# A layer's step from attention to feed-forward: the first group's turned rows by one f32 activation each, its gathers earlier

## The chip, the cores and the metric

One Trainium2 chip, of which the kernel uses one core. The core has five engines that run their own instruction streams, in order, and wait for each other by semaphores: TensorE (PE: matrix products and transposes; PEld is its weight load), VectorE (DVE), ScalarE (ACT), GpSimd (POOL) and SyncE (SP, which here only issues transfers). The metric is the device time of one execution in microseconds; a change of about 0.5% can be told from none.

## The reference, cut to what matters

```python
def _forward(x, Wq, Wk, Wv, Wo, bo, ln1_g, ln1_b, W1, b1, W2, b2, ln2_g, ln2_b):
    for i in range(DEPTH):                       # 4 layers, 3125 tokens of 256
        h = _layernorm(x, ln1_g[i], ln1_b[i])
        x = x + _linear_attn(h, Wq[i], Wk[i], Wv[i], Wo[i], bo[i])
        h = _layernorm(x, ln2_g[i], ln2_b[i])
        x = x + (jax.nn.gelu(h @ W1[i] + b1[i], approximate=False) @ W2[i] + b2[i])
    return x
...
agg = jax.ops.segment_sum(h[src], dst, num_segments=N)   # 50000 edges, of the graph layer
...
x = x + _L0_gnn_ref(xn, edge_index, ...) + _L0_mix_ref(xn[None], ...)[0]
x = x + _L0_ffn_ref(_layernorm(x, axis=-1)[None], ...)[0]   # 8 experts
```

The attention is linear: the softmax of k runs over all tokens, so the context matrix of a layer is known only when all tokens have been through k, q and v. Everything is f32, and each f32 operand of a large product is held as two f16 halves.

## The kernel before

The 3125 tokens are 25 tiles of 125 rows; five tiles are a group (625 rows), and there are five groups. A layer has an attention phase and a feed-forward phase, each a loop over the five groups. In a feed-forward step of group g TensorE runs, in this order: the first feed-forward product of g (`ff1`, eight chunks of 128 columns of the hidden layer, each in two parts of 375 and 250 rows into the PSUM tensor FFP), between its chunks six aggregates of the graph layer (`aggregate`), the attention output of group g+1, the second product of g (`ff2`), and among these the transposes of the second norm of group g+1 (`turn(U2, ...)`). Nothing stands ahead of group 0, so its attention output, norm and transposes run alone at the joint between attention and feed-forward, once a layer.

A norm goes so: VectorE takes moments (`moments`), GpSimd makes a scale of them (`rstd`: instruction VE, then RS), VectorE normalises five tiles into H2 (the tensor QS), TensorE turns them into PSUM (PT, two banks) in three steps of two, two and one tiles (PAIRS: 250, 250, 125 rows of each of two chunks), ScalarE scales and shifts them twice (`ln_hi`), once to the f16 half in FT and once in f32 in place in PT, and VectorE subtracts (`ln_lo`) to the low half in FT. Pairs 0 and 2 share a bank, so the turn of pair 2 waits until pair 0 has been subtracted. `ff1` waits for the low halves of all three pairs (semaphore U2.lo).

The aggregates need edge rows gathered from HBM: a slot holds 512 of them, gathered by four GpSimd instructions (`gathers`, L447) into KV, after SyncE has loaded the index list of the slot (IDXR) and the slot's aggregate of the group before is done. A group has six slots (RING). In a layer's attention phase GpSimd also scales q (`phase_a`: QN, L462) once VectorE has the row sums (RINV), and splits weights. Of group 0's six slots two are gathered at the end of the layer before, and four at the joint, two ahead of the scales and two behind.

The order on each engine is that of the code, written by hand; SyncE's transfers queue in its own order.

Of the kernel before, what the change touches and what calls it, by code (L numbers as in the profile page):

```python
# [23 lines left out]
ALU = mybir.AluOpType  # L24
ACT = mybir.ActivationFunctionType
# [7 lines left out]
GT = TT * TG  # L33
NG = N // GT
NT = N // TT
KC = D // P
# [11 lines left out]
RING = 6  # L48
EXTRA = UNITS - L * NG * RING
# [21 lines left out]
def build(nc, a):  # L71
    ctx = ExitStack()
    with ctx:
# [19 lines left out]
        H2 = QS  # L93
# [32 lines left out]
        V = KV[:TT, V0:V0 + TG * D].bitcast(F16).rearrange("p (s n) -> p s n", s=2)  # L126
        KE = hid32[:, 0:KC * GT].rearrange("p (c n) -> p c n", c=KC)
# [87 lines left out]
        names = """edge_consts dst_float list_step bn_step xn_hl_hi xn_hl_lo xn_stored z_init ctx_scl fac ctx_turned k_sum consts consts0 prm0_loaded prm_loaded wa_loaded wa_used wa_step wa_split wb_loaded wb_used wb_split k_mm k_max v_hi q_max qv_mm qv_evac q_exp q_sum q_rinv q_norm q_turned q_hi q_lo ke ke_turned kt_hi kt_lo ctx_zero ctx_mm ctx_acc ctx_lo bo_loaded bo_up m_mm m_sum m_hi m_lo ao_mm ao_evac f1_mm g_hi g_lo f2_mm f2_evac eps_ready out_stored held dst_loaded cnt cnt_mm g_list list_ready consts1 bias_step oh_loc oh_done agg_mm agg_add gw_loaded zs z_turned zt t_mm t_evac t_stat bn_mv bn_b xhl_loaded xhl_used th_relu th_hi th_lo y_mm y_evac y_stat r_relu r_turned x1 x_in_loaded x_in_used x_plus mw_loaded mw_used mw_split rw_lo x_tok log_mm log rt comb cbg cb_turned ct cb_mm cb_add e1_mm eg_hi eg_lo e2_mm e_out""".split()  # L215
# [143 lines left out]
        def _(pool):  # L359
# [80 lines left out]
            def gathers(n, slots):  # L440

                for r in slots:
                    pool.wait_ge(idx_loaded[r], 16 * n + 16)

                    hold(pool, S["agg_mm"], n * RING + r + 1)
                    for c in range(EC):
                        pool.indirect_dma_start(  # L447
                            out=GAT[:, r, c, :], out_offset=None, in_=a["xn_hl"],
                            in_offset=bass.IndirectOffsetOnAxis(ap=IDXR[:, r, 2 * c:2 * c + 1].bitcast(U32), axis=0))\
                            .then_inc(gathered[r], 16)  # L450
# [3 lines left out]
            with pool.Fori(0, L) as l:  # L454
# [16 lines left out]
                with pool.Fori(1, NG) as g:  # L471
                    phase_a(g)

                gathers(l * NG, range(EXTRA, 4))
                rstd(U2, l * NG)
                gathers(l * NG, range(4, RING))
# [54 lines left out]
        def _(pe):  # L531
# [109 lines left out]
            def ff1(l, g, n, free):  # L641

                pe.wait_ge(U2.lo, 3 * n + 4)
                for m in range(FC):
                    if m >= 2:

                        pe.wait_ge(S["g_lo"], 16 * n + 2 * m - 2 + 1)
                    for p, (off, w) in enumerate(PARTS):
                        mm3(FFP[:, 2 * (m % 2) + p, :w],
                            lambda x, k: WBs[:, x, W10 + k * FF + m * P:W10 + k * FF + (m + 1) * P],  # L650
                            lambda y, k: ft(y, k, g * GT + off, w), KC).then_inc(S["f1_mm"], 1)
                    u = m - 1
                    if 0 <= u < RING:

                        aggregate(n, u, free if u < 2 else (S["agg_add"], n * RING + u))
# [34 lines left out]
            with pe.Fori(0, L) as l:  # L690
# [67 lines left out]
                turn(U2, n0, H2, {0: (U1.lo, 3 * (n0 + NG) + 1), 2: (U2.lo, 3 * n0 + 2)})  # L758
# [184 lines left out]
        def _(act):  # L943
# [19 lines left out]

            act.wait_ge(S["prm0_loaded"], 48)
# [114 lines left out]
            with act.Fori(0, L) as l:  # L1079
# [10 lines left out]
                ln_hi(U2, n0, 0, PRM[:, 4:6], PRM[:, 6:8])  # L1090
# [134 lines left out]
        def _(v):  # L1225
# [369 lines left out]
            with v.Fori(0, L) as l:  # L1595
# [37 lines left out]
                ln_lo(U2, n0, 0)  # L1633
# [133 lines left out]
            n = 6  # L1767
# [157 lines left out]
```

## Time and profile before

| | us |
|---|---|
| median of 3 runs (lowest, highest) | 1807.98 (1807.32, 1813.56) |
| the profiled execution | 1806.72 |
| its span in the trace | 1805.0 |
| TensorE busy | 1523.2 |
| VectorE busy | 1227.3 |
| ScalarE busy | 971.4 |
| GpSimd busy | 718.1 |

The span runs from the first to the last instruction; 1.7 us lie around it. Sums are made on the profiled execution, which is 1.3 us below the median of the runs. In the rows below, times are from the span's start, and a row of the timeline may merge several instructions (x4).

### The profile page before, as it was taken

How to read it: one execution, taken by the hardware profiler on the slowest of the kernel's cores; microseconds unless marked ns; L12 is line 12 of the kernel's file. 1: busy time of each engine (PE TensorE's matmuls, PEld its weight loads, DVE VectorE, ACT ScalarE, POOL GpSimd, SP SyncE). 2: the span in 40 equal slices, each digit the busy share in tenths (PEclk: the TensorE clock that was granted, in tenths of full speed). 3: DMA queues.
4: the chain of work that ended last, by engine and by line, in shares of the span. 5: the costliest groups of instructions: out<-in, count | busy, mean ns of one | idle time of the engine just before them, and what ended most of it. 6: DMA issues, size and time to landing. Idle time of an engine off the chain costs nothing.

```text
span 1805.0 us, 41000 instructions
## 1 busy us (share of the span) xinstructions
PE 1523.2 (84%) x11587; PEld 1243.2 (69%) x11587; DVE 1227.3 (68%) x3646; ACT 971.4 (54%) x2287; POOL 718.1 (40%) x805
## 2 busy tenths in 40 slices
PE   0486899979599998959999887999898678999998
PEld 0265788866488876648888565887765566777777
DVE  6888677759677766967775796776554575555555
ACT  6664566645456664545665454555547533454444
POOL 4334666603656651356764236665431130000000
PEclk9999899999899999989999997999998758999999
DMA  5211332310133320023332012388722110000000
GB/s 118 77 31 47 86 85 80 87 27 28 55 82 85 87 78 16 28 61 88 93 87 71 12 33 68 85 76 73 71 72 63 58 57 1 15 0 14 14 15 15
DMA packets 66827, 101.14 MB, mean 56 GB/s; under 512 B 28284, under 2 KB 47762, under 8 KB 66706
## 3 DMA queue, kind: packets, MB, share of 16 engines
q0 software_dynamic: 23424, 63.99, 16.8%
q1 hardware_dynamic: 43282, 35.69, 7.6%
q8 instruction: 57, 0.93, 0.2%
q14 instruction: 64, 0.52, 0.1%
HBM read 93.24 MB, written 6.40 MB: 55 GB/s over the span
## 4 chain that ended last, share of the span: by engine, by line
PE 62%; DVE 14%; ACT 11%; issue 8%; POOL 3%; DVEq 1%; DMA 1%; ACTq 0%; SPq 0%; POOLq 0%
PE FFP L561 25%; PE TM L561 21%; PE TM L637 6%; ACT PT L961 3%; ACT FT L959 3%; PE FFP L790 2%; POOL KV L447 2%; PE PT L711 2%; PE PT L553 2%; DVE X L1509 1%; ACT HID L1023 1%; DVE ST L1514 1%; DVE HID L1415 1%; PE TM L882 1%; PE PT L613 1%
## 5 line engine op out<-in xcount | busy, mean ns | idle before, releaser
L447 POOL DMA_INDIRECT KV<-xn_hl,IDXR x488 | 470.6, 964 | 258.9 <-issue 135.5
L561 PE MATMUL FFP<-FT,WBs 128*128 (+2 forms) x1920 | 288.2, 302 | 18.5 <-DVE FT L1256 16.5
L561 PE MATMUL TM<-WBs,HID 128*125 128x256 f16 x2400 | 282.7, 276 | 11.9 <-DVE X L1509 11.8
L561 PEld LDWEIGHTS TM<-WBs,HID 128*125 128x125 f16 x2400 | 269.7, 139 | 16.4 <-issue 13.7
L561 PEld LDWEIGHTS FFP<-FT,WBs 128*128 128x128 f16 x1920 | 189.2, 99 | 96.6 <-issue 14.3
L959 ACT ACTIVATE FT<-PT,PRM 128x250 f32 (+3 forms) x240 | 133.2, 555 | 208.5 <-PE PT L553 208.5
L1072 ACT ACTIVATE HID<-FFP,PRM 128x375 f16<-128x375 f32 x320 | 168.2, 526 | 135.2 <-PE FFP L561 135.2
L1529 DVE TENSOR_TENSOR HID<-FFP,HID 128x375 f16<-128x375 f32 x320 | 147.4, 480 | 49.1 <-ACT FFP L1074 48.5
L1202 ACT ACTIVATE HID<-FFP,EB 128x375 f16<-128x375 f32 (+1 forms) x160 | 83.7, 523 | 150.6 <-PE FFP L561 150.6
L561 PE MATMUL TM<-KV,HID 128*125 128x256 f16 (+1 forms) x1200 | 154.6, 277 | 5.9 <-DVE X L1840 3.8
L1074 ACT ACTIVATE FFP<-FFP,PRM 128x375 f32<-128x375 f32 x320 | 159.5, 498 | 0.0
L561 PE MATMUL TM<-WAs,FT 128*125 128x512 f16 x600 | 143.7, 381 | 12.8 <-DVE QS L1460 12.2
L561 PEld LDWEIGHTS TM<-KV,HID 128*125 128x125 f16 x1200 | 133.3, 137 | 19.6 <-DVE X L1818 11.7
L561 PE MATMUL FFP<-FT,KV 128*128 (+2 forms) x960 | 145.7, 303 | 0.3 <-issue 0.3
L462 POOL TENSOR_TENSOR QN<-QS,RINV 125x256 f32<-125x256 f32 x100 | 59.0, 615 | 213.3 <-DVE RINV L1472 213.3
L1509 DVE SCALAR_TENSOR_TENSOR X<-TM,X 125x256 f32 (+1 forms) x200 | 83.2, 418 | 76.1 <-PE TM L583 62.3
L1818 DVE SCALAR_TENSOR_TENSOR X<-TM,Z,X 125x256 f32 (+1 forms) x200 | 92.7, 478 | 60.6 <-PE TM L561 60.5
L637 PE MATMUL TM<-KV,OH 128*125 128x256 f16 x976 | 126.7, 273 | 1.6 <-DVE OH L1392 1.6
L961 ACT ACTIVATE PT<-PT,PRM 128x250 f32<-128x250 f32 (+1 forms) x240 | 127.5, 531 | 0.0
L1256 DVE TENSOR_TENSOR FT<-PT,FT 128x500 f32 (+1 forms) x132 | 77.7, 589 | 72.2 <-ACT PT L961 71.6
L561 PEld LDWEIGHTS FFP<-FT,KV 128*128 128x128 f16 (+1 forms) x960 | 94.2, 99 | 40.9 <-issue 7.3
L1809 DVE TENSOR_TENSOR HID<-FFP,HID 128x375 f16<-128x375 f32 (+1 forms) x160 | 72.9, 477 | 69.0 <-ACT FFP L1204 68.5
(226 smaller groups left out, 2641.4 us busy)
## 6 DMA issues: line engine op xcount, KB each, us to landing
STB<-in_wb SPq DMA_DIRECT2D x20, 410.0 KB, 3.5
KV<-xn_hl,IDXR POOLq DMA_INDIRECT x488
STA<-in_wa SPq DMA_DIRECT2D x25, 205.0 KB, 2.9
WBs<-in_mw SPq DMA_DIRECT2D x5, 819.5 KB, 4.3
X<-in_x SPq DMA_DIRECT2D x5, 560.0 KB
xn_hl<-KV SPq DMA_DIRECT2D x5, 560.0 KB
QS<-in_x SPq DMA_DIRECT2D x5, 560.0 KB
out<-X SPq DMA_DIRECT2D x5, 560.0 KB
```

What stands on the lines that cost most here:

```text
L447: pool.indirect_dma_start(out=GAT[:, r, c, :], out_offset=None, in_=a["xn_hl"], in_offset=bass.IndirectOffsetOnAxis(ap=IDXR[:, r, 2 * c:2 ...
L561: last = pe.matmul(out, lhs(x, k), rhs(y, k), start=(k == 0 and s == 0), stop=(not more and k == chunks - 1 and s == len(PASSES) - 1))
L637: last = pe.matmul(TM[:TT, u % 2, :D], OH[:, u, c, :], GAT[:, u, c, s * D:(s + 1) * D], start=(c == 0 and s == 0), stop=(c == EC - 1 and s ...
L959: act.activation(ft(0, c, g * GT + off, w), ps, ACT.Identity, bias=bias[:, c:c + 1], scale=scale[:, c:c + 1]).then_inc(U.hi, 1)
L961: act.activation(ps, ps, ACT.Identity, bias=bias[:, c:c + 1], scale=scale[:, c:c + 1]).then_inc(U.hi, 1)
L1072: act.activation(HID[:, 0, m, off:off + w], ps, ACT.Gelu, bias=PRM[:, 8 + m:9 + m], scale=1 / W_UP).then_inc(S["g_hi"], 1)
L1074: act.activation(ps, ps, ACT.Gelu, bias=PRM[:, 8 + m:9 + m], scale=1 / W_UP).then_inc(S["g_hi"], 1)
L1202: act.activation(HID[:, 0, 2 * q + m, off:off + w], ps, ACT.Gelu, bias=EB1[:, ds(e * KC + m, 1)], scale=1 / W_UP).then_inc(S["eg_hi"], 1)
L1256: v.tensor_tensor(FT[:, 1, :, ds(g * GT + off, w)], PT[:, i % 2, 0:500].rearrange("p (c w) -> p c w", c=KC)[:, :, :w], FT[:, 0, :, ds(g * ...
L1509: v.scalar_tensor_tensor(x, TM[:TT, j % 2, :D], scale, x, ALU.mult, ALU.add).then_inc(evac, 1)
L1529: v.tensor_tensor(HID[:, 1, m, off:off + w], FFP[:, 2 * (m % 2) + p, :w], HID[:, 0, m, off:off + w], ALU.subtract).then_inc(S["g_lo"], 1)
L1818: v.scalar_tensor_tensor(xt_, TM[:TT, j % 2, :D], CB[:, :, :].rearrange("p t e -> p (t e)")[:, ds(g * (TG * E) + e + j * E, 1)], xt_, ALU. ...
```

## The change

Three edits. At the joint, ScalarE runs one f32 activation for each chunk of a pair into LNF, a piece of SBUF that held attention's exponentials (the tensor HID), six in place of twelve; VectorE casts each pair to the f16 half in FT and subtracts, both from SBUF. The turn of pair 2 waits for the activations of pair 0. The wait of `ff1` is split, in every group: its first part (375 rows) waits for pairs 0 and 1, its second for pair 2. And the four slots that GpSimd gathered at the joint are gathered in attention, one ahead of each of groups 1 to 4, whose loop is written out.

```diff
+        LNF = hid32[:, 0:KC * GT]
...
-                with pool.Fori(1, NG) as g:
+                for g in range(1, NG):
+                    if EXTRA + g - 1 < RING:
+                        gathers(l * NG, (EXTRA + g - 1,))
                     phase_a(g)
-
-                gathers(l * NG, range(EXTRA, 4))
                 rstd(U2, l * NG)
-                gathers(l * NG, range(4, RING))
...
             def ff1(l, g, n, free):
-                pe.wait_ge(U2.lo, 3 * n + 4)
                 for m in range(FC):
...
                     for p, (off, w) in enumerate(PARTS):
+                        if m == 0:
+                            pe.wait_ge(U2.lo, 3 * n + 3 + p)
...
-                turn(U2, n0, H2, {0: (U1.lo, 3 * (n0 + NG) + 1), 2: (U2.lo, 3 * n0 + 2)})
+                turn(U2, n0, H2, {0: (U1.lo, 3 * (n0 + NG) + 1), 2: (U2.hi, 12 * n0 + 4)})
...
+            def ln_first(U, u, scale, bias):
+
+                for i, (off, w) in enumerate(PAIRS):
+                    act.wait_ge(U.turned, 3 * u + i + 2)
+                    for c in range(KC):
+                        act.activation(LNF[:, KC * off + c * w:KC * off + (c + 1) * w], PT[:, i % 2, c * 250:c * 250 + w],
+                                       ACT.Identity, bias=bias[:, c:c + 1], scale=scale[:, c:c + 1]).then_inc(U.hi, 2)
...
-                ln_hi(U2, n0, 0, PRM[:, 4:6], PRM[:, 6:8])
+                ln_first(U2, n0, PRM[:, 4:6], PRM[:, 6:8])
...
-                ln_lo(U2, n0, 0)
+
+                def first_hi(i):
+                    off, w = PAIRS[i]
+                    v.wait_ge(U2.hi, 12 * n0 + 4 * (i + 1))
+                    v.tensor_copy(FT[:, 0, :, off:off + w], LNF[:, KC * off:KC * (off + w)].rearrange("p (c w) -> p c w", c=KC))\
+                        .then_inc(S["ln_first"], 1)
+
+                def first_lo(i):
+                    off, w = PAIRS[i]
+                    v.wait_ge(S["ln_first"], 3 * l + i + 1)
+                    v.tensor_tensor(FT[:, 1, :, off:off + w], LNF[:, KC * off:KC * (off + w)].rearrange("p (c w) -> p c w", c=KC),
+                                    FT[:, 0, :, off:off + w], ALU.subtract).then_inc(U2.lo, 1)
+
+                for i in range(3):
+                    first_hi(i)
+                    first_lo(i)
```

GpSimd at the joint, before: from the last weight split of attention (WBs) over the loop's end to the scales (VE, RS), KV being the gathered rows.

```order
L428 TENSOR_TENSOR WBs<-STB,WBs 128x820
L233 REGISTER_ALU
L471 REGISTER_ALU [waits wb_split]
L471 COMPARE_AND_BRANCH
L443 ISA
L233 ISA [waits idx_loaded2]
L447 DMA KV<-xn_hl,IDXR 128x512 [waits agg_mm]
L447 DMA KV<-xn_hl,IDXR 128x512 x3
L233 REGISTER_ALU [waits idx_loaded3]
...
L368 TENSOR_SCALAR VE<-MV 125x5 [waits ln2_moments]
L370 TENSOR_TENSOR RS<-VE,EXPO 125x5 [waits ln2_scales]
L233 REGISTER_ALU [waits idx_loaded4]
```

GpSimd after the change: ahead of group 4's scaling of q, and from there to the scales.

```order
L234 REGISTER_ALU [waits wb_split,idx_loaded5]
L448 DMA KV<-xn_hl,IDXR 128x512 [waits agg_mm]
L448 DMA KV<-xn_hl,IDXR 128x512 x3
L460 ISA
L462 ISA [waits q_turned]
L463 TENSOR_TENSOR QN<-QS,RINV 125x256 [waits q_rinv] x3
L462 REGISTER_ALU
...
L429 TENSOR_TENSOR WBs<-STB,WBs 128x820
L234 REGISTER_ALU
L234 REGISTER_ALU [waits wb_split]
L369 TENSOR_SCALAR VE<-MV 125x5 [waits ln2_moments]
L371 TENSOR_TENSOR RS<-VE,EXPO 125x5 [waits ln2_scales]
```

Nothing but the wait for the moments stands between the last weight split and the scales now; one slot's four gathers stand ahead of each of groups 1 to 4.

VectorE at the joint, from the normalised tiles (QS) to the first subtraction of the hidden layer (HID<-FFP), before:

```order
L1249 TENSOR_SCALAR QS<-X,MV,RS 125x256 x4
L1255 ISA
L1256 TENSOR_TENSOR FT<-PT,FT 128x2x250 [waits ln2_hi]
...
L1255 REGISTER_ALU
L1256 TENSOR_TENSOR FT<-PT,FT 128x2x125 [waits ln2_hi]
L1528 ISA
L1529 TENSOR_TENSOR HID<-FFP,HID 128x375 [waits g_hi]
```

and after:

```order
L1258 TENSOR_SCALAR QS<-X,MV,RS 125x256 x4
L1645 ISA
L1646 CAST FT<-HID 128x2x250 [waits ln2_hi]
L1652 TENSOR_TENSOR FT<-HID,FT 128x2x250 [waits ln_first]
...
L1645 REGISTER_ALU
L1646 CAST FT<-HID 128x2x125 [waits ln2_hi]
L1652 TENSOR_TENSOR FT<-HID,FT 128x2x125 [waits ln_first]
L1537 ISA
L1538 TENSOR_TENSOR HID<-FFP,HID 128x375 [waits g_hi]
```

Three casts come to VectorE, and its subtractions read LNF (HID) in place of PT.

TensorE at the joint, from the turn of pair 2 (PT) to the first product (FFP), before:

```order
L550 REGISTER_ALU [waits ln2_h]
L553 MATMUL PT<-IDF,QS 128x125 [waits ln2_lo]
L553 MATMUL PT<-IDF,QS 128x125
L561 MATMUL FFP<-FT,WBs 128x375 [waits ln2_lo]
L561 MATMUL FFP<-FT,WBs 128x375 x5
L561 MATMUL FFP<-FT,WBs 128x250 x6
```

and after:

```order
L550 ISA [waits ln2_h]
L553 MATMUL PT<-IDF,QS 128x125 [waits ln2_hi]
L553 MATMUL PT<-IDF,QS 128x125
L649 REGISTER_ALU
L561 MATMUL FFP<-FT,WBs 128x375 [waits ln2_lo]
L561 MATMUL FFP<-FT,WBs 128x375 x5
L561 MATMUL FFP<-FT,WBs 128x250 [waits ln2_lo]
L561 MATMUL FFP<-FT,WBs 128x250 x5
```

The turn waits for activations, and the six products of 250 columns have the second wait to themselves.

## Rows read from the trace of the kernel before

**Rows 1.** The page, chain of work that ended last: shares by engine.

```profile
PE 62%; DVE 14%; ACT 11%; issue 8%; POOL 3%; DVEq 1%; DMA 1%; ACTq 0%; SPq 0%; POOLq 0%
```

**Rows 2.** Timeline, TensorE, joint of layer 1: start, us, what, [idle before <-releaser].

```profile
476.56 3.64 PE L561 MATMUL TM<-M,FT 128*125 128x256 f16 x30 [1.99 <-DVE M L1623]
...
487.96 1.93 PE L553 MATMUL PT<-IDF,QS 125*128 125x125 f32 x8 [7.75 <-DVE QS L1249]
...
494.67 5.33 PE L561 MATMUL FFP<-FT,WBs 128*128 128x375 f16 x24 [2.25 <-DVE FT L1256]
```

**Rows 3.** Timeline, VectorE, joints of layers 0, 1 and 3: moments and normalising.

```profile
176.44 0.45 DVE L1519 BATCH_NORM_AGGREGATE MV<-ST 125x2 f32<-125x6 f32 x5
...
180.50 1.87 DVE L1249 TENSOR_SCALAR QS<-X,MV,RS 125x256 f32<-125x256 f32 x5 [2.59 <-POOL RS L370]
...
481.47 0.45 DVE L1519 BATCH_NORM_AGGREGATE MV<-ST 125x2 f32<-125x6 f32 x5
...
487.17 1.88 DVE L1249 TENSOR_SCALAR QS<-X,MV,RS 125x256 f32<-125x256 f32 x5 [4.13 <-POOL RS L370]
...
1099.34 0.45 DVE L1519 BATCH_NORM_AGGREGATE MV<-ST 125x2 f32<-125x6 f32 x5
...
1101.67 1.87 DVE L1249 TENSOR_SCALAR QS<-X,MV,RS 125x256 f32<-125x256 f32 x5 [0.86 <-POOL RS L370]
```

**Rows 4.** Timeline, GpSimd, joint of layer 1.

```profile
475.64 1.07 POOL L447 DMA_INDIRECT KV<-xn_hl,IDXR  x1 [1.27 <-issue]
...
485.56 0.20 POOL L368 TENSOR_SCALAR VE<-MV 125x5 f32<-125x5 f32 x1
```

**Rows 5.** Timeline, GpSimd, joint of layer 3.

```profile
1099.99 0.20 POOL L368 TENSOR_SCALAR VE<-MV 125x5 f32<-125x5 f32 x1 [0.74 <-DVE MV L1519]
```

**Rows 6.** Timeline, ScalarE, joint of layer 1: the first and third activations.

```profile
489.09 0.56 ACT L959 ACTIVATE FT<-PT,PRM 128x250 f16<-128x250 f32 x1 [13.04 <-PE PT L553]
...
489.99 0.56 ACT L959 ACTIVATE FT<-PT,PRM 128x250 f16<-128x250 f32 x1
```

**Rows 7.** The page, costliest groups: busy, mean ns of one, idle before, releaser.

```profile
L561 PE MATMUL FFP<-FT,WBs 128*128 (+2 forms) x1920 | 288.2, 302 | 18.5 <-DVE FT L1256 16.5
```

**Rows 8.** One line's instructions, the gathers: ns min/median/max, first and last start.

```profile
L447 POOL DMA_INDIRECT KV<-xn_hl,IDXR x488: 942/949/1233, 83.3 to 1300.1; - x163
```

**Rows 9.** Timeline, GpSimd, attention of layer 1, groups 1 and 2.

```profile
422.09 1.76 POOL L462 TENSOR_TENSOR QN<-QS,RINV 125x256 f32<-125x256 f32 x3 [7.72 <-DVE RINV L1472]
...
437.29 1.76 POOL L462 TENSOR_TENSOR QN<-QS,RINV 125x256 f32<-125x256 f32 x3 [8.75 <-DVE RINV L1472]
```

**Rows 10.** Timeline, SyncE: the index lists of layer 1's group 0.

```profile
374.99 4.40 SPq L297 DMA_DIRECT2D IDXR<-in_edges  x4
```

**Rows 11.** VectorE, single lines and a group kept by shape: subtraction, copy, cast.

```profile
L1256 DVE TENSOR_TENSOR FT<-PT,FT 128x500 f16<-128x500 f32 x40 | 27.1, 679 | 38.9 <-ACT PT L961 38.6 <-DVEq L1374 0.3
...
L1652 DVE COPY H<-Z x4: 810/828/2800, 1321.3 to 1349.5; 125x1280 f32 x4
...
L1363 DVE CAST HID<-HID x1: 281/281/281, 53.1 to 53.1; 8x256 f16<-8x256 f32 x1
```

**Rows 12.** Timeline, TensorE and VectorE, start of layer 3's group 3.

```profile
1229.59 0.27 PE L583 MATMUL TM<-BIAS,SEL 128*125 128x256 f16 x1
1229.70 3.37 PE L561 MATMUL FFP<-FT,WBs 128*128 x24
...
1235.34 0.87 DVE L1529 TENSOR_TENSOR HID<-FFP,HID 128x375 f16<-128x375 f32 x2
...
1236.26 1.77 PE L561 MATMUL FFP<-FT,WBs 128*128 x12
```

**Rows 13.** Timeline, TensorE, later in layer 3's group 3.

```profile
1245.84 2.97 PE L561 MATMUL FFP<-FT,WBs 128*128 x12 [1.98 <-DVE HID L1529]
```

**Rows 14.** Busy by stretch: us, five engines busy (x), TensorE's clock, DMA.

```profile
485.00:487.00 2.00, 0.00 (x0) 0.00 (x0) 0.00 (x0) 0.00 (x0) 1.84 (x3) 0.51 0.42 123
...
499.00:501.00 2.00, 2.00 (x19) 1.74 (x17) 1.70 (x7) 1.60 (x4) 0.00 (x0) 1.00 0.00 0
```

More of the change, by code:

```diff
@@ L213, in build @@
         UX, U1, U2, U3 = Unit("x"), Unit("1"), Unit("2"), Unit("3")
-        names = """edge_consts dst_float list_step bn_step xn_hl_hi xn_hl_lo xn_stored z_init ctx_scl fac ctx_turned k_sum consts consts0 prm0_loaded prm_loaded wa_loaded wa_used wa_step wa_split wb_loaded wb_used wb_split k_mm k_max v_hi q_max qv_mm qv_evac q_exp q_sum q_rinv q_norm q_turned q_hi q_lo ke ke_turned kt_hi kt_lo ctx_zero ctx_mm ctx_acc ctx_lo bo_loaded bo_up m_mm m_sum m_hi m_lo ao_mm ao_evac f1_mm g_hi g_lo f2_mm f2_evac eps_ready out_stored held dst_loaded cnt cnt_mm g_list list_ready consts1 bias_step oh_loc oh_done agg_mm agg_add gw_loaded zs z_turned zt t_mm t_evac t_stat bn_mv bn_b xhl_loaded xhl_used th_relu th_hi th_lo y_mm y_evac y_stat r_relu r_turned x1 x_in_loaded x_in_used x_plus mw_loaded mw_used mw_split rw_lo x_tok log_mm log rt comb cbg cb_turned ct cb_mm cb_add e1_mm eg_hi eg_lo e2_mm e_out""".split()
+        names = """edge_consts dst_float list_step bn_step xn_hl_hi xn_hl_lo xn_stored z_init ctx_scl fac ctx_turned k_sum consts consts0 prm0_loaded prm_loaded wa_loaded wa_used wa_step wa_split wb_loaded wb_used wb_split k_mm k_max v_hi q_max qv_mm qv_evac q_exp q_sum q_rinv q_norm q_turned q_hi q_lo ke ke_turned kt_hi kt_lo ctx_zero ctx_mm ctx_acc ctx_lo bo_loaded bo_up ln_first m_mm m_sum m_hi m_lo ao_mm ao_evac f1_mm g_hi g_lo f2_mm f2_evac eps_ready out_stored held dst_loaded cnt cnt_mm g_list list_ready consts1 bias_step oh_loc oh_done agg_mm agg_add gw_loaded zs z_turned zt t_mm t_evac t_stat bn_mv bn_b xhl_loaded xhl_used th_relu th_hi th_lo y_mm y_evac y_stat r_relu r_turned x1 x_in_loaded x_in_used x_plus mw_loaded mw_used mw_split rw_lo x_tok log_mm log rt comb cbg cb_turned ct cb_mm cb_add e1_mm eg_hi eg_lo e2_mm e_out""".split()
         S = {n: sem(n) for n in names}
```

## The prediction

> **What bounds the kernel now.** I read the page first: the chain of work that ended last is 62% TensorE, 14% VectorE, 11% ScalarE [rows 1]. Inside a layer TensorE is the bound nearly everywhere; it stands still only at a few joints. The joint between attention and feed-forward is the longest, so I read it next on the timeline of layer 1, engine by engine. TensorE ends its attention products at 480.2, starts to turn the first group at 487.96, and starts the first feed-forward product at 494.67 [rows 2]: 14.5 us, of which it works under 3. Two chains fill this time.
>
> The first is the second norm's scale. VectorE has the moments at 481.92 (481.47 and 0.45), and normalises only at 487.17 [rows 3]. GpSimd should turn moments into scales at once, but it is in order and stands in eight gathers that began at 475.64; its first scale instruction starts at 485.56 [rows 4]. Layer 3 shows the price without that queue: there the moments come last, GpSimd waits for them, and normalising starts 1.88 us after they end (1099.79 to 1101.67) [rows 3, 5].
>
> The second is from the turned rows to the first product. At T = 489.09, 0.02 after the first pair of tiles is turned, ScalarE begins. It runs twelve activations, two per chunk, at about 0.45 us a start (two from 489.09 to 489.99) [rows 6]; VectorE's subtraction for a pair waits for four of them, the third pair's turn waits for the first subtraction, and the product waits for all three: 494.67 - 489.09 = 5.58 us [rows 2, 6]. The other three layers repeat it within 0.01.
>
> Then I looked where else the first product of a group waits for these rows. The grouped line of those products has 16.5 us of waiting for VectorE's subtraction in FT [rows 7]. The four joints are 4 x 2.25 = 9.0 of it [rows 2]; 7.5 is left; on the timeline it lies in 14 of the 16 later groups, 0.54 each on the mean, with the third pair as the last to come.
>
> **The change part by part.** The sum is made against the profiled execution, 1806.7 us, of which the span is 1805.0; the 1.7 around it stays. The median of the runs shown is 1.3 above, 1808.0.
>
> *Gathers.* Sixteen gather instructions a layer move from around the scales into GpSimd's idle time in attention, four ahead of each of groups 1 to 4, with their data transfers. They take 0.95 us each [rows 8], with 0.3 between, 5.0 for four. The idle time ahead of group 1 is 7.72 us, ahead of the other three 8.75 [rows 9], so 2.7 to 3.7 us is over. Before a gather after other work there can be another 1.3 us (the row at 475.64 has 1.27 of idle put to nothing else [rows 4]); 1.4 is left even then, and I cost the move at nothing there. If that cover went, TensorE would wait for the q rows that GpSimd scales behind the gathers. Their index lists are loaded from 374.99 on, some 40 us ahead [rows 10]; all aggregates of the group before are done by then. What it gives: normalising at 1.88 us after the moments in every layer. Layer 0 needs 3.61 now (176.89 to 180.50), layer 1 5.25 [rows 3], layer 2 repeats layer 1 with 5.22, layer 3 needs 1.88. Gains 1.73 + 3.37 + 3.34 + 0 = **8.4 us**. The gathers that stood behind the scales are needed later than they come now and give nothing.
>
> *Turned rows of the first group.* Six activations go; six f32 ones write SBUF, at the same 0.45 a start. VectorE gets three casts, and its subtractions read SBUF. Working from T: the first pair's second activation ends at T + 1.0, the cast starts at T + 1.05. A cast of 2 x 250 f32 to f16 isn't in the trace. One bound is a pass at one element a cycle, as the subtraction of the same shape, 0.68 us. The other is two a cycle: the copy of 1280 f32 within SBUF takes 0.83, where a subtraction of 500 takes 0.68, and a cast of 256 takes 0.28 [rows 11]; both fit 0.15 us and a nanosecond for each 1.92 elements, which gives 0.41 for 500. I take 0.41, as the nearest rows are of the same kind. Cast, 0.04 for its own signal, subtraction 0.68: T + 2.18. The second pair (activations done at T + 1.9) starts as the first one's last instruction drains, T + 2.1, cast and subtraction end at T + 3.2, product at T + 3.3. The third pair's turn now waits for activations alone (T + 1.0), its activations end at T + 2.7, and its subtraction at about T + 3.9. The second part of the first product comes after six products of 375 columns, at least 1.0 us (24 of both widths take 5.33 here), so at T + 4.3 at the earliest: no wait. The load of the gelu table, which follows ScalarE's last activation, moves forward with it. Gain 5.6 - 3.3 = 2.3 us (2.32 before rounding) in each of four layers, **9.3 us**; with casts at one element a cycle, 2 x 0.27 less each, 7.1. The copy's slowest instance is 2.80 us, beside a GpSimd instruction [rows 11]; behind the scales GpSimd now waits for index lists that come only after the group's aggregates, so this cover holds.
>
> *The split wait.* The changed wait stands in the function that every group uses, so it also acts on the 14 later groups: their first 375 columns start when the second pair is ready, which is long before. How a group runs without that wait is shown by layer 3's group 3: its first product starts at 1229.70, as the one before it still drains (1229.59 + 0.27), 0.16 ahead of its end [rows 12]. So each of the 14 gains its wait and 0.16: 7.5 + 2.2 = 9.7 us. Two things speak for less. In layer 3's group 3 VectorE ends what TensorE needs next at 1236.21 and TensorE starts on it at 1236.26 [rows 12]: 0.05 to spare, so where VectorE's tail of the group before is later, it takes some back. And later in that group TensorE waits 1.98 us for VectorE in the midst of its products, as no other group of the kernel does [rows 13]; two of the 14 waits lie ahead of it in the same layer, and if what is late there does not move with TensorE, their time is waited there instead. I leave out these two (a seventh), take **8.3 us**, and keep 5 and 9.7 as bounds.
>
> *TensorE's clock.* At the joint the granted clock falls to 0.50 (half, 1.2 GHz) after TensorE has been idle from 480.2, at 485 to 487, and is at 1.00 (2.4 GHz) again at 499 to 501, four microseconds into the products [rows 14]. The first 24 products take 5.33 us for it; at full clock the same 24 take 3.37 (the later row [rows 12]). After the change the idle time before the turn is 4.4 us in place of 7.7, and the products start sooner behind the turn. If the clock held, each layer would gain 2.0 more (8 in all); if it came back later by 2 us, each would lose 1.0 (4 in all). I see no reason for either end and take 0.
>
> Sum: 8.4 + 9.3 + 8.3 = 26.0; 1806.7 - 26.0 = 1780.7, **1781 us**.
>
> **A rule that speaks against it.** In the trace the gathers take 942 to 1233 ns whatever VectorE does beside them [rows 8]. The Trainium skill, "SBUF — State Buffer", section "Who interferes with whom", says that GpSimd and VectorE share a pair of ports that an instruction holds whole, and that a VectorE copy or cast in its two-port mode keeps GpSimd from writing the descriptors of its own DMAs. By it the gathers would run longer in attention, where VectorE is busier; the sum stays 1781 as long as a gap of four gathers isn't held up by more than 2.7 us, and beyond that the time is rival 4's. The copy of 2.80 us [rows 11] is such a hold-up in the other direction, behind GpSimd.
>
> **The rivals.** (1) *The split wait moves to VectorE*: the 14 later groups gain nothing, as the next product waits for the halves of the activations instead. The margin of 0.05 us speaks for it, the undelayed group 3 against it. 1780.7 + 8.3 = 1789. Chance 0.14. (2) *The clock comes back later* by up to 3 us at each joint, or falls elsewhere as everything moves: 4 x 1.5 = 6, 1787. Chance 0.09. (3) *Casts at one element a cycle or held up*: 2.2 less, 1783. Chance 0.06. (4) *Slower: the gathers overrun their gaps in attention.* GpSimd then scales q late, and TensorE's turn of q, in the same phase, waits. With margins of 2.7 and 3.7 us, sixteen groups in all, each microsecond beyond them costs up to 16; the 26 of gain are gone at 1.6 beyond, so when four gathers take about 9 to 10 us in place of 5.0. Against it: the narrow spread of 488 gathers, and that VectorE's work in those gaps reads PSUM. At 2 us beyond, 1813. Chance 0.03. (5) *It doesn't do what it says*: the joints shorten, but the time is waited again later, as in layer 3's group 3, 1803. Chance 0.04.
>
> **How the numbers follow.** Forecast 0.64. Range: below, all terms at their better bounds, 1806.7 - 8.4 - 9.3 - 9.7 - 4 (half of the clock's gain) = 1775; above, 8.4 + 7.1 + 5, with 3 lost on the clock, 1789, and rivals 1 to 3 lie within; the measured median may stand 1.3 above its profile, so 1774 to 1791. About 0.5% (9 us) is what a measurement can tell from no change: faster is the forecast and rivals 1 to 3, 0.93; same rival 5, 0.04; slower rival 4, 0.03.
>
> **What the profile after would show.** GpSimd's scales within 0.3 us of the moments in all layers; four gathers ahead of groups 1 to 4 and q scaled at the same distance as now; 3.3 us from the first turned pair to the first product, with casts of 0.41; and no waiting for FT in later groups, so that each of these is 0.5 to 1 us shorter. I am wrong if the cast takes over 0.7, if a wait for g_lo stands where the wait for FT was, or if the turn of q waits for GpSimd.

## The result, and the profile after

The changed kernel takes 1802.61 us (median of 8 runs, 1800.86 to 1807.49); eight runs of the kernel before beside it have a median of 1810.16. The ratio is 0.9963, 95% interval 0.9947 to 0.998: about 7 us faster, where 26 were forecast. The profiled execution took 1800.86 us, 5.9 less than that of before (1806.7); its span is 1799.1.

What the prediction said of the joint is there. GpSimd waits for the moments now, and VectorE normalises 1.88 us behind them. Timelines of GpSimd and VectorE, joint of layer 1 (start, duration, what, idle before and who ended it), as in [rows 3, 4]:

```profile
488.79 0.20 POOL L369 TENSOR_SCALAR VE<-MV 125x5 f32<-125x5 f32 x1 [11.77 <-DVE MV L1528]
...
488.15 0.45 DVE L1528 BATCH_NORM_AGGREGATE MV<-ST 125x2 f32<-125x6 f32 x5
490.48 1.71 DVE L1258 TENSOR_SCALAR QS<-X,MV,RS 125x256 f32<-125x256 f32 x5 [0.86 <-POOL RS L371]
```

From ScalarE's start to the first product it is 495.50 - 492.21 = 3.29 us, where [rows 2, 6] have 5.58. Timelines of ScalarE, VectorE and TensorE, the same place:

```profile
492.21 2.64 ACT L970 ACTIVATE HID<-PT,PRM 128x250 f32<-128x250 f32 x6 [10.77 <-PE PT L553]
...
493.26 0.42 DVE L1646 CAST FT<-HID 128x500 f16<-128x500 f32 x1 [1.06 <-ACT HID L970]
493.72 0.69 DVE L1652 TENSOR_TENSOR FT<-HID,FT 128x500 f16<-128x500 f32 x1
...
495.50 4.78 PE L561 MATMUL FFP<-FT,WBs 128*128 128x375 f16 x24 [1.55 <-DVE FT L1652]
```

On the page, the line of the first products has 6.2 us of waiting for FT left, which is the four joints (4 x 1.55); the 7.5 us of the later groups [rows 7] are gone. The chain that ended last has 18% VectorE where [rows 1] have 14%, and less TensorE:

```profile
PE 57%; DVE 18%; issue 9%; ACT 9%; POOL 3%; DVEq 2%; DMA 1%; ACTq 0%; SPq 0%; POOLq 0%
...
L561 PE MATMUL FFP<-FT,WBs 128*128 (+2 forms) x1920 | 286.2, 301 | 7.4 <-DVE FT L1652 6.2
```

To see where the rest went I cut each layer at six events that both timelines have. Differences of starts in us, layers 0 / 1 / 2 / 3 (the last scaling is the row with which the last group's begins):

| stretch | before | after | sum of the differences |
|---|---|---|---|
| first to last scaling of q (QN) | 60.50 / 60.51 / 60.51 / 60.51 | 63.67 / 63.68 / 63.67 / 63.69 | +12.7 |
| last scaling of q to the first residual | 9.78 / 9.77 / 9.78 / 12.94 | 12.83 / 12.83 / 12.82 / 12.80 | +9.0 |
| first residual to moments | 5.52 / 4.00 / 4.01 / 4.70 | 5.91 / 4.61 / 5.92 / 4.68 | +2.9 |
| moments to the first feed-forward product | 11.56 / 13.20 / 13.17 / 9.50 | 7.52 / 7.35 / 7.60 / 7.28 | -17.7 |
| feed-forward (layer 3: to its last moments) | 219.2 / 219.5 / 219.6 / 205.1 | 216.7 / 215.9 / 216.5 / 203.2 | -11.1 |

What is left (-1.7) lies ahead of layer 0 and behind layer 3; all of it makes -5.9. So 28.8 us were gained where 26.0 were forecast, and 24.6 were lost in attention and at its end, where the prediction put nothing. Two of these figures need care. The 17.7 is not all the change's doing: where moments come later, as here, the scales have less to wait for, and in the run below with the loop written out, where no gather moved, this stretch is 6.6 shorter than before too. And in layer 3 the kernel before already had the longer second stretch (12.94): its mean clock is 0.67 there (1084 to 1097), with the joint's subtraction at 0.66 us.

The attention groups are 16.26 us apart from group 1 on, where they were 15.20 [rows 9]. The gathers are not what GpSimd's scaling of q waits for. Timeline of GpSimd, layer 1, a whole group:

```profile
458.07 0.87 POOL L427 TENSOR_SCALAR STB<-STB 128x820 f32<-128x820 f32 x1
459.03 1.74 POOL L429 TENSOR_TENSOR WBs<-STB,WBs 128x820 f16<-128x820 f32 x1
461.80 0.99 POOL L448 DMA_INDIRECT KV<-xn_hl,IDXR  x1 [1.04 <-issue]
...
465.60 0.95 POOL L448 DMA_INDIRECT KV<-xn_hl,IDXR  x1 [0.30 <-issue]
470.71 1.76 POOL L463 TENSOR_TENSOR QN<-QS,RINV 125x256 f32<-125x256 f32 x3 [4.17 <-DVE RINV L1481]
```

Four gathers end at 466.55, and GpSimd then stands for 4.17 us until VectorE has RINV. VectorE is late because of one instruction, a copy of two numbers for each partition (KM into KMX). Timeline of VectorE at that place:

```profile
458.93 0.16 DVE L1446 TENSOR_SCALAR NKB<-KM 128x2 f32<-128x2 f32 x1
459.05 1.74 DVE L1448 COPY KMX<-KM 128x2 f32<-128x2 f32 x1
460.70 0.48 DVE L1433 TENSOR_TENSOR HID<-PT,HID 128x128 f32<-128x128 f32 x2
461.10 0.47 DVE L1455 TENSOR_SCALAR HID<-HID,FAC 128x128 f32<-128x128 f32 x2
```

It starts 0.02 us behind GpSimd's subtraction L429 and ends with it. In the kernel before the two stood the other way round; timelines of GpSimd and VectorE, layer 1, group 1:

```profile
425.70 0.88 POOL L426 TENSOR_SCALAR STB<-STB 128x820 f32<-128x820 f32 x1
426.80 1.74 POOL L428 TENSOR_TENSOR WBs<-STB,WBs 128x820 f32 x1 [0.23 <-POOL STB L426]
...
426.70 0.17 DVE L1439 COPY KMX<-KM 128x2 f32<-128x2 f32 x1
426.91 0.49 DVE L1424 TENSOR_TENSOR HID<-PT,HID 128x128 f32<-128x128 f32 x2
427.33 1.50 DVE L1446 TENSOR_SCALAR HID<-HID,FAC 128x128 f32<-128x128 f32 x2
```

The copy went 0.10 ahead of the subtraction and took 0.17; the two scalings of CTXA behind it took 1.50 in place of 0.47, but they stand behind the sums (L1424). TensorE turns q behind these sums. In the kernel before it does so without a wait; in the changed kernel it waits 0.86 us for them, in 12 groups 10.4 us together, most of the 12.7. Timelines of TensorE at these two places, before and after:

```profile
428.04 1.02 PE L613 MATMUL PT<-IDF,QN 125*128 125x125 f32 x8
```

```profile
461.43 1.05 PE L613 MATMUL PT<-IDF,QN 125*128 125x125 f32 x8 [0.86 <-DVE HID L1433]
```

What moved is the 0.23 us between GpSimd's two instructions of a split. In the loop the wait for the first one's result stood as an instruction of its own (FUSED_REGOPS, on GpSimd's sequencer, POOLq); written out, the subtraction carries it, and follows after 0.09. One line's instructions, the subtraction of the split, before and after:

```profile
L428 POOL TENSOR_TENSOR WBs<-STB,WBs x20: 1739/1748/1969, 105.2 to 1086.4; 128x820 f32 x16, 128x820 f16<-128x820 f32 x4
L428 POOLq FUSED_REGOPS  x16: 79/79/84, 120.0 to 1086.2; - x16
```

```profile
L429 POOL TENSOR_TENSOR WBs<-STB,WBs x20: 1733/1738/1749, 105.0 to 1086.2; 128x820 f16<-128x820 f32 x20
```

At the joint the same happens to VectorE's subtraction L1622 (two inputs in SBUF); its groups by shape, before and after:

```profile
L1439 DVE COPY KMX<-KM 128x2 f32<-128x2 f32 x20 | 3.4, 169 | 0.0
L1446 DVE TENSOR_SCALAR HID<-HID,FAC 128x128 f32<-128x128 f32 x40 | 25.8, 687 | 1.0 <-ACT FAC L1009 0.7 <-issue 0.2
L1613 DVE TENSOR_TENSOR HID<-HID 128x256 f16<-128x256 f32 x4 | 1.9, 484 | 0.1
```

```profile
L1448 DVE COPY KMX<-KM 128x2 f32<-128x2 f32 x20 | 22.1, 1107 | 0.0
L1455 DVE TENSOR_SCALAR HID<-HID,FAC 128x128 f32<-128x128 f32 x40 | 13.4, 378 | 1.0 <-ACT FAC L1018 1.0
L1622 DVE TENSOR_TENSOR HID<-HID 128x256 f16<-128x256 f32 x4 | 7.8, 1943 | 0.1
```

The three groups grew from 31.1 to 43.3 us together, but what counts is whom the hold meets: two scalings off the path before, the copy and the joint's subtraction, both on it, after. That is theory A. Rival B: the gathers themselves slow the attention (their descriptors, or their data). Rival C: the gains at the joint are given back later.

### The profile page after: what moved, and what is told of

The parts are those of the page before. It is cut to its first block, busy times and chain, and to the rows that moved or that the text cites. A ratio compares the mean times of both kernels' runs of the same rounds, so it can differ in the third digit from the quotient of the medians.

```text
span 1799.1 us, 40968 instructions
## 1 busy us (share of the span) xinstructions
PE 1528.1 (85%) x11587; PEld 1243.7 (69%) x11587; DVE 1238.7 (69%) x3658; ACT 962.8 (54%) x2263; POOL 718.0 (40%) x805
## 4 chain that ended last, share of the span: by engine, by line
PE 57%; DVE 18%; issue 9%; ACT 9%; POOL 3%; DVEq 2%; DMA 1%; ACTq 0%; SPq 0%; POOLq 0%
PE TM L561 21%; PE FFP L561 21%; PE TM L637 5%; PE FFP L791 2%; PE PT L553 2%; ACT PT L962 2%; DVE HID L1424 2%; ACT FT L960 1%; POOL KV L448 1%; ACT HID L1032 1%; DVE QS L1469 1%; DVE QSUM L1477 1%; DVE KMX L1440 1%; PE PT L613 1%; DVE X L1518 1%
## 5 line engine op out<-in xcount | busy, mean ns | idle before, releaser
L960 ACT ACTIVATE FT<-PT,PRM 128x250 f32 (+3 forms) x216 | 120.2, 556 | 161.5 <-PE PT L553 161.4
L561 PE MATMUL TM<-WAs,FT 128*125 128x512 f16 x600 | 148.2, 390 | 12.7 <-DVE QS L1469 12.0
L561 PEld LDWEIGHTS TM<-WAs,FT 128*125 (+1 forms) x600 | 79.0, 140 | 59.3 <-issue 16.9
L962 ACT ACTIVATE PT<-PT,PRM 128x250 f32<-128x250 f32 (+1 forms) x216 | 114.9, 532 | 0.0
```

The lines of the kernel that those rows point to most:

```text
L561: last = pe.matmul(out, lhs(x, k), rhs(y, k), start=(k == 0 and s == 0), stop=(not more and k == chunks - 1 and s == len(PASSES) - 1))
L960: act.activation(ft(0, c, g * GT + off, w), ps, ACT.Identity, bias=bias[:, c:c + 1], scale=scale[:, c:c + 1]).then_inc(U.hi, 1)
L962: act.activation(ps, ps, ACT.Identity, bias=bias[:, c:c + 1], scale=scale[:, c:c + 1]).then_inc(U.hi, 1)
```

## Experiments

Each ratio is against the kernel before, run beside it. The differences in us are (ratio - 1) x 1806.7, with the same interval.

| kernel | ratio, 95% interval | us against before |
|---|---|---|
| changed kernel | 0.9963 (0.9947 to 0.998) | -7 (-10 to -4) |
| loop written out alone | 1.0089 (1.0059 to 1.012) | +16 (+11 to +22) |
| changed, subtraction behind the copy | 0.9932 (0.9907 to 0.9957) | -12 (-17 to -8) |
| changed, later subtraction at the joint alone | 0.9894 (0.9873 to 0.9914) | -19 (-23 to -16) |
| changed, both later | 0.9851 (0.9824 to 0.9878) | -27 (-32 to -22) |
| changed, a maximum in place of the copy | 0.994 (0.9916 to 0.9963) | -11 (-15 to -7) |
| changed, loop and gathers as before | 0.9929 (0.9902 to 0.9956) | -13 (-18 to -8) |
| split wait alone | 0.9944 (0.9922 to 0.9965) | -10 (-14 to -6) |
| gathers and both later alone | 0.9986 (0.9968 to 1.0005) | -3 (-6 to +1) |
| both later alone | 1.0031 (1.0013 to 1.0049) | +6 (+2 to +9) |
| changed, loop kept, one set moved | 0.9832 (0.9811 to 0.9853) | -30 (-34 to -27) |

**The loop written out, nothing else** (kernel before):

```diff
-                with pool.Fori(1, NG) as g:
+                for g in range(1, NG):
                     phase_a(g)
```

> The kernel before, with GpSimd's loop over attention groups 1 to 4 written out and nothing else: the gathers stay at the joint, the turned rows and the wait stay as they were. Theory A (written out, the subtraction of the split starts about 0.13 us sooner behind the scaling, just ahead of VectorE's copy into KMX, which then lasts as long as the subtraction): the copy takes 1.7 us in groups 2 to 4 of each layer where it took 0.17, the three spacings of a layer grow from 15.2 to 16.26 us, the subtraction L1613 at the joint takes 1.9 us: 12.7 + 6 us, about 1829 us. Rival B (the gathers among the attention groups are what slows these): no change, about 1810 us, the copy at 0.17 us.

1824.61 us. A loop written out, with every gather where it was, costs 16 us (18.7 were expected, inside the interval). The spacings are 16.25 us, and the rows are those of the changed kernel; timelines of GpSimd and VectorE, layer 1:

```profile
449.69 1.74 POOL L428 TENSOR_TENSOR WBs<-STB,WBs 128x820 f16<-128x820 f32 x1
...
449.71 1.74 DVE L1439 COPY KMX<-KM 128x2 f32<-128x2 f32 x1
```

Rival B falls. At the joints one part of the theory is off: the subtraction L1613 is held for its whole time only in layer 0 (1.95 us) and takes 0.63 to 0.77 in the others, where VectorE comes to it later.

**The subtraction of the split put later**, in three kernels; the third has both waits:

```diff
# behind the copy
+                if g < NG - 1:
+                    hold(pool, S["k_max"], 8 * i + 16)
                 pool.wait_ge(S["wb_split"], 3 * i + 2)
                 pool.tensor_tensor(WBs[:, 1, ds(g * WBS, WBS)], STB[:, :], WBs[:, 0, ds(g * WBS, WBS)],
# at the joint alone
+                if g == NG - 1:
+                    hold(pool, S["ctx_lo"], 3 * l + 3)
# both
+                if g < NG - 1:
+                    hold(pool, S["k_sum"], 2 * i + 4)
+                else:
+                    hold(pool, S["ctx_lo"], 3 * l + 3)
```

> The changed kernel, in which GpSimd's subtraction of the split in groups 1 to 4 waits until VectorE's copy into KMX of the next group is done; the last group of a layer is left as it is. Theory A: the copy is back at 0.17 us, the two scalings of CTXA behind it are held instead (1.5 us for two, as before), spacings of 15.1 to 15.2 us, 12.7 us less than the changed kernel, about 1790 us. Rival B: no change, about 1802 us, spacings of 16.26 us.

1797.03 us. The copy is at 0.17 and the two scalings take 1.82. The spacings are 15.33, 0.93 less, but the first of each layer is 15.27 where it was 14.90: 12 x 0.93 - 4 x 0.37 = 9.7 us by the timeline, and 6 by the ratios, whose intervals allow both. 12.7 were expected; the 3 that lack on the timeline are the hold on the scalings, longer here. The order of copy and subtraction is thus worth about what theory A says.

> The changed kernel, in which the subtraction of the split waits in the last group of each layer alone, until VectorE's subtraction at the joint is done. Theory A: spacings stay at 16.26 us with the copy at 1.7 us, the subtraction at the joint is back at 0.42 us, and the way from the last group's scaled q rows to the first residual is 9.8 us where the changed kernel has 12.8 us (1.5 us of hold, and 1.5 us of products at half the clock behind it): about 1802.6 - 12 = 1791 us. If the clock falls there whatever the hold does: 11.3 us, about 1797 us.

1789.84 us, 12 less than the changed kernel by the ratios, as expected. VectorE's subtraction takes 0.43, and from the last scaling of q to the first residual it is 9.76 us in layers 1 to 3 (11.37 in layer 0). That this stretch shrinks by 3.0, twice the 1.5 of the hold, is TensorE's clock. In layer 0 the mean clock is 0.76 with the subtraction at 0.43 us, so the clock can be low there without the hold. The same stretch of layer 1 in the changed kernel and in this one (length, busy time of PE, PEld, DVE, ACT, POOL, clock, DMA):

```profile
470.70:483.50 12.80, 6.61 (x55) 5.46 (x56) 8.53 (x18) 3.45 (x7) 5.53 (x7) 0.78 0.00 0
```

```profile
466.70:476.40 9.70, 5.06 (x56) 4.35 (x57) 6.91 (x18) 3.45 (x7) 5.53 (x7) 1.00 0.00 0
```

The same products take 1.55 us more of TensorE at a mean clock of 0.78.

> The changed kernel, in which the subtraction of the split waits in groups 1 to 4 until VectorE is past the last operation of the next group that reads and writes SBUF alone ahead of the q rows (KSG), and in the last group of a layer until its subtraction at the joint is done. Theory A: neither the copy (0.17 us) nor the scalings of CTXA (0.47 us for two) nor the subtraction at the joint (0.45 us) is held; spacings of about 14.65 us (1.6 less than the changed kernel, 12 times), 0.5 us in each first spacing, 1.5 us at each of 4 joints: about 1802 - 27 = 1775 us. Rival B: about 1802 us. A third way: the subtraction, begun 2.5 us later, pushes the gathers or the next split onto the path; then more than 1790 us, with the q rows' scaling waiting for GpSimd itself.

1782.43 us, 20 less than the changed kernel by the ratios, where 27 were expected. Spacings are 14.77 and 15.20, the joint's stretch is 9.76 in every layer. The 14.65 was wrong: with the hold gone (0.48 us for two scalings), VectorE waits for ScalarE instead. Timeline of VectorE, layer 1:

```profile
435.24 0.17 DVE L1452 COPY KMX<-KM 128x2 f32<-128x2 f32 x1
435.46 0.49 DVE L1437 TENSOR_TENSOR HID<-PT,HID 128x128 f32<-128x128 f32 x2
435.87 0.48 DVE L1459 TENSOR_SCALAR HID<-HID,FAC 128x128 f32<-128x128 f32 x2
436.27 0.15 DVE L1461 TENSOR_TENSOR KSG<-KS,FAC 128x2 f32<-128x2 f32 x1
436.91 0.42 DVE L1469 TENSOR_REDUCE QMX<-TM 125x8 f32<-125x256 f32 x1 [0.49 <-ACT KV L1025]
```

So a hold of 1.0 us on the two scalings, behind the sums, costs nothing in the spacings of 15.20 and 0.13 in each first one (14.90 for 14.77), and one of 1.57 on the copy, ahead of them, costs 1.06 a spacing; the rest is about the 0.49 that VectorE else waits for ScalarE here.

**A maximum in place of the copy** (changed kernel):

```diff
-                v.tensor_copy(KMX[:, :, 2], KM[:, :]).then_inc(S["k_max"], 1)
+                v.tensor_reduce(KMX[:, :, 2], KM[:, :].unsqueeze(2), AX, ALU.max).then_inc(S["k_max"], 1)
```

> The changed kernel, in which VectorE writes KM into KMX by a maximum over an axis of one element in place of the copy: the same two numbers for each partition, at the same place and time. Theory A in its narrow form (only those VectorE operations are held that read and write SBUF in the way a copy does): the maximum takes 0.1 to 0.2 us beside the subtraction, the hold falls on the two scalings of CTXA (1.4 to 1.5 us), which stand behind the sums that TensorE waits for; spacings of 15.2 to 15.3 us, the joint as in the changed kernel, about 1796 us. Rival P (any VectorE operation with operands in SBUF alone is held): the maximum takes 1.7 us, spacings of 16.26 us, 1802 us.

1796.18 us. Timelines of GpSimd and VectorE, layer 1, group 1:

```profile
419.29 1.74 POOL L429 TENSOR_TENSOR WBs<-STB,WBs 128x820 f16<-128x820 f32 x1
...
419.33 0.16 DVE L1448 TENSOR_REDUCE KMX<-KM 128x2 f32<-128x2 f32 x1
419.55 0.49 DVE L1433 TENSOR_TENSOR HID<-PT,HID 128x128 f32<-128x128 f32 x2
419.96 1.16 DVE L1455 TENSOR_SCALAR HID<-HID,FAC 128x128 f32<-128x128 f32 x1
```

The maximum starts 0.04 behind the subtraction and takes 0.16 in the midst of it, as do the sums that read PSUM and SBUF; the scaling, SBUF to SBUF, is held to the subtraction's end (419.29 + 1.74 = 421.03; 419.96 + 1.16 = 421.12). The spacings are 15.20. Rival P falls: what is held depends on the kind of instruction.

**The terms of the prediction apart.** The change without its part on GpSimd:

```diff
+                with pool.Fori(1, NG) as g:
                     phase_a(g)
+                gathers(l * NG, range(EXTRA, 4))
                 rstd(U2, l * NG)
+                gathers(l * NG, range(4, RING))
```

> The changed kernel with the gathers back at the joint and GpSimd's loop as before: the f32 activations, the casts and the split wait alone. The two terms of the prediction for these are 9.3 and 8.3 us. Theory A: both arrive, 1810 - 17.6 = about 1792 us, the copy into KMX at 0.17 us, spacings of 15.2 us. Rival B expects the same here. Rival C (the gains are given back in the feed-forward, by a later wait): 1800 us or more.

1795.51 us: 13 faster, the 17.6 at the edge of the interval. Copy 0.17 us, spacings 15.20, as expected; rival C falls. By the ratios the change without this part is 6 us faster than the whole; their intervals overlap.

The split wait alone in the kernel before, its edit as in the change's diff:

> The kernel before with the split wait of the first products alone. The term of the prediction: 8.3 us (5 to 9.7), so about 1799 us; each of the three feed-forward stretches of layers 0 to 2 2.1 us shorter (in the changed kernel they are 2.5 to 3.6 us shorter, which would make about 1797 us). If the wait returns on VectorE or ScalarE: 1805 us or more.

1793.91 us, 10 faster, near the 8.3. But part of it is not the later groups: the split wait also brings the first product of each joint forward. Timelines of ScalarE and TensorE, joint of layer 1:

```profile
487.62 0.56 ACT L960 ACTIVATE FT<-PT,PRM 128x250 f16<-128x250 f32 x1 [12.04 <-PE PT L553]
...
492.08 4.74 PE L561 MATMUL FFP<-FT,WBs 128*128 128x375 f16 x24 [1.13 <-DVE FT L1257]
```

From ScalarE's start to the product it is 4.46 us in every layer, 1.12 less than before: 4.5 in all, which the prediction had put into the term of the turned rows and this run's expectation did not count. The three stretches of feed-forward are 0.7, 4.5 and 2.1 shorter; layer 3's is 0.8 longer, as TensorE waits 3.1 us there for normalised rows (QS), where it waited 1.0 before. That is 6.4 in all, inside the bounds of 5 and 9.7. From this kernel to the one above the f32 activations are added: ScalarE's start to the product goes from 4.46 to 3.29 in every layer, 1.17 of gain each. In the time of these two runs it is not seen; their medians and ratios agree within the noise.

The gathers with both later waits, without the rest of the change:

> The kernel before with the gathers among the attention groups and the later subtraction, without the f32 activations, the casts and the split wait. If the gathers themselves cost nothing in attention: spacings of 14.8 and 15.2 us as in the run with the later subtraction, scales within 0.3 us of the moments, 8.4 us less than before by the first term, about 1798 us. If the gathers cost something there that the later subtraction hides: 1805 us or more.

1802.48 us, 3 faster, where 8 to 9 were expected. The profiled execution took 1810.49 us, 8 above the median of the twelve, so what is read below as lost need not hold for the median. From the moments to the first product the four joints together are 7.9 us shorter, so the term is there; spacings of 14.77 and 15.20 say that the gathers cost nothing in attention. But in layers 1 and 2 the stretch from the last scaling of q to the first residual is 1.3 to 1.4 us longer at a lower clock (in layer 3 it is 1.6 shorter), and the one to the moments 1.5 longer in layer 1 and 0.8 in layer 3. Against the run with both later waits alone, below, it is 8 us faster by the ratios, but there the gathers stand later than in the kernel before. The first of these stretches in layer 1:

```profile
466.50:477.70 11.20, 6.53 (x56) 5.73 (x57) 6.94 (x18) 3.45 (x7) 5.55 (x7) 0.85 0.00 0
```

**Both later waits alone** in the kernel before, the last group of the loop written out for it:

```diff
-                with pool.Fori(1, NG) as g:
+                with pool.Fori(1, NG - 1) as g:
                     phase_a(g)
+                phase_a(NG - 1)
```

> The kernel before with the later subtraction alone (the last group of GpSimd's loop written out, since it waits for another operation). In the kernel before the copy was not held and the two scalings that were held cost 0.1 us in each first spacing: 1806 to 1809 us, spacings of 14.8 and 15.2 us, the gathers of the joint up to 0.8 us later. If the later subtraction is itself a gain of this size (rival to the reading that it only gives back what the change took): 1795 us or less.

1808.45 us, as expected, 3 above the median of before in the same runs and 6 by the ratio: no gain of its own, even a small loss. The later waits repair; they do not pay for anything else. The loss is the gathers at the joint, which stand behind the subtraction: in layer 1 the scales start 19.65 us after the last scaling of q (488.67 - 469.02) where it was 17.86 (485.56 [rows 4] - 467.70), 1.8 us in place of the 0.8 expected, since VectorE's subtraction itself comes 1.4 us later there.

**The loop kept** (changed kernel), one set of gathers ahead of it and the others back at the joint:

```diff
-                for g in range(1, NG):
-                    if EXTRA + g - 1 < RING:
-                        gathers(l * NG, (EXTRA + g - 1,))
+                gathers(l * NG, (EXTRA,))
+                with pool.Fori(1, NG) as g:
                     phase_a(g)
+                gathers(l * NG, range(EXTRA + 1, 4))
                 rstd(U2, l * NG)
+                gathers(l * NG, range(4, RING))
```

> The changed kernel with GpSimd's loop over groups 1 to 4 kept as a loop: one of the four gather sets stands behind the first group, ahead of the loop, one set ahead of the scales at the joint and two behind them. Theory A: with the loop kept the copy is not held (0.17 us, spacings of 14.9 and 15.2 us) although gathers run in the first gap of the attention, and the joint's subtraction takes 0.4 us; the scales start within 0.5 us of the moments, so all of the prediction's 26.0 us arrive but what the clock changes: 1780 to 1787 us. Rival B: the first spacing is longer than 14.9 us. If one set of gathers ahead of the scales is still too much: 4 to 8 us less gain, 1788 to 1792 us.

1778.34 us (1776.93 to 1779.23), ratio 0.9832: the fastest of all, a little under the 1780 to 1787 expected, and within 3 us of the 1781 that was forecast for the change. Its terms bear the forecast out: from the last scaling of q to the first product the four joints are 18.1 us shorter than before (17.7 forecast from gathers and turned rows), and the feed-forward stretches 9.8 (8.3 forecast). The first spacing has a set of gathers in it and is 14.90; the others are 15.20. Timelines of GpSimd and VectorE, layer 1:

```profile
435.57 1.75 POOL L429 TENSOR_TENSOR WBs<-STB,WBs 128x820 f32 x1 [0.23 <-POOL STB L427]
...
477.21 0.20 POOL L369 TENSOR_SCALAR VE<-MV 125x5 f32<-125x5 f32 x1 [3.36 <-DVE MV L1530]
...
435.45 0.17 DVE L1450 COPY KMX<-KM 128x2 f32<-128x2 f32 x1
```

The 0.23 us is back, the copy goes first, and GpSimd still waits 3.36 us for the moments: for prompt scales it was enough to take one set of four gathers away from in front of them.

## Why the prediction was wrong

**The step that failed** is the move of the gathers, where it says "1.4 is left even then, and I cost the move at nothing there". The room for the gathers was judged rightly: the groups of four take 4.8 us, their median is 950 ns where it was 949 [rows 8], and GpSimd has 4.17 us to spare ahead of the scaling of q (1.06 of it from the longer spacing; 2.39 ahead of group 1). But the move writes the loop out, and the step counted only the gathers. Each split's subtraction came 0.14 us sooner against the scaling ahead of it (0.09 for 0.23), which put it ahead of VectorE's copy. That cost 12.7 us in attention (12 spacings of 16.26 for 15.20) and, with the joint's subtraction, 9.0 + 2.9 at its end, about half of these 11.9 by TensorE's clock (mean 0.78 behind the held subtraction of layer 1). TensorE's turn of q does wait, as the prediction's last sign of being wrong had it, but for VectorE's sums and not for GpSimd. The loop written out alone (+16), the two later waits (-12 at the joint, -20 together, from the changed kernel) and the kept loop (-30 against before) show it from four sides. The order of copy and subtraction stands in no group that the prediction read; it had to be read on the timelines of the two engines side by side.

**The rule that was weighed** was turned to the wrong victim. The prediction took from it that VectorE may keep GpSimd from writing descriptors, and no run here shows that. It also named the copy of 2.80 us [rows 11] as a hold-up in the other direction, and did not ask which of VectorE's instructions in attention stand beside GpSimd's. The Trainium skill, "SBUF — State Buffer", section "Who interferes with whom", states that copies, casts and tensor-scalar operations in their two-port modes contend with GpSimd, that tensor-tensor operations with two inputs in SBUF contend with a GpSimd instruction that reads SBUF, that a reduction doesn't on trn2, and that whoever issues first holds the other back for its whole instruction. The traces agree where they bear on it: copy 1.74 us, scalings 1.50, the joint's subtraction 1.94, the maximum 0.16.

**Step by step.** *Scales and turned rows*: forecast 8.4 + 9.3 = 17.7; from moments to the first product 17.7 were gained, with scales 0.2 us behind the moments, 3.29 us from T to the product (3.3 forecast) and casts of 0.42 (0.41). That the sum is met exactly is luck, as later moments had a part in it; the 18.1 of the kept loop is the better test. Of the 2.3 us a joint that went to the activations, 1.12 are the split wait's. *Split wait*: forecast 8.3 (5 to 9.7); feed-forward became 11.1 us shorter here, 9.8 with the kept loop and 6.4 by the wait alone. Layer 3, of which two waits were left out, gave 1.9, 1.1 and -0.8. No longer wait for g_lo came there in the changed kernel (0.8 us for 2.0), but one for normalised rows did (2.6 for 1.0), which the prediction did not name. *Clock*: taken as 0; the first 24 products of the layers take 5.45, 4.78, 5.41 and 4.86 us for 5.07, 5.34, 5.45 and 5.45, 0.8 less in all; but the clock had fallen ahead of that, in the products of the attention's output (6.22, 4.92, 6.22 and 4.99 for 5.16, 3.64, 3.64 and 5.00), behind VectorE's held subtraction. *q at the same distance as now*: wrong, 16.26. *Rivals*: rival 4 had the place, longer spacings in attention, but not the mechanism: GpSimd didn't overrun, it held VectorE. None of the five was what happened, and a change of less than 0.5% had been given 0.04.

**What stays open.** At the joints the clock falls in some layers and not in others, in the same kernel and with the same work; it moves single stretches by 1.3 to 1.5 us, and what decides it was not found. The hold is not needed for it: layer 3 of the kernel before and layer 0 of the run with the later subtraction at the joint have it too. It may be why the run with the gathers and both later waits shows the term of the scales at its place, but only 3 of its 8 us in the time; that was not tested.

## What to carry to other kernels

Before a queue's work is moved or its loop written out, list what each engine does beside it, and mark the pairs of GpSimd and VectorE instructions of which one holds the other: a lead of 0.1 us decides which of them waits. Put the hold where it falls behind what others wait for, by a wait on purpose; or use a form that isn't held, as the maximum for the copy. And move as little as the gain needs: one set of gathers gave all of the scales' term, and left the loop as it was.

## What the runs showed of the hardware

- A VectorE copy of 128x2 f32 took 0.17 us ahead of GpSimd's subtraction of 128x820 and 1.74 behind it; the price is what is left of GpSimd's instruction, not the length of its own.
- It works in the other direction too. At the joint of the kernel before VectorE's subtraction started 0.06 us ahead of GpSimd's, and GpSimd's took 1.96 where it takes 1.74 else; timelines of VectorE and GpSimd:

```profile
472.35 0.42 DVE L1613 TENSOR_TENSOR HID<-HID 128x256 f16<-128x256 f32 x1
...
472.41 1.96 POOL L428 TENSOR_TENSOR WBs<-STB,WBs 128x820 f32 x1 [0.22 <-POOL STB L426]
```

- On GpSimd a wait that stands as an instruction of its own puts 0.23 us between two operations, one that the operation carries 0.09.
